# A graph attention kernel: prologue and V stage divided anew over four engines, with other load times and column sums

### What does this kernel compute?

```python
def layernorm(x): m, v = x.mean(-1), x.var(-1); return (x - m) / sqrt(v + 1e-5)

h = relu(layernorm(x))
Wh = h @ W                                         # 8192 x 64
e = leaky_relu((Wh @ a[:64]) + (Wh @ a[64:]).T, 0.2)   # 8192 x 8192
att = softmax(where(adj > 0, e, -9e15), axis=1)
x = x + elu(att @ Wh)

h = relu(layernorm(x))
agg = einsum('ji,jd->id', adj, h)                  # sums down the columns
x = x + relu(agg @ U.T / adj.sum(0)[:, None])
```

### What does the change do?

- The ring has 14 slots; x, hT and Wh lie one slot lower. There are 5 buffers of signs in place of 3.
- Prologue: GpSimd centres three groups of four and squares the last two, ScalarE squares the first two and W, and 13 of 16 copies of Wh are ScalarE's (VectorE kept 8 before, now 3). The first row of s is broadcast by four matmuls from s0 itself, without the four products on GpSimd. TensorE makes 50 and 16 transposes into a bank that nothing reads, around that of W.
- V stage: one buffer holds both factors. VectorE multiplies the first, GpSimd the second; one ScalarE operation stores both high parts and one VectorE operation both low parts. GpSimd makes no high or low parts. In units 1, 3, ... 13 ScalarE makes the sign that VectorE made.
- Loads 4 to 8 are issued at other places of GpSimd's program, load 8 among them instead of in its later loop.
- Four column-sum rounds stand ahead of unit 0 in place of three. The exponentials of alpha and beta come in unit 10 in place of 2; the steps after stripe 0 come at other units.

```diff
-SLOTS = 15
+SLOTS = 14
 LAG = US + 12
 HELD = NU - 3 * US
-SPARE = 7
+SPARE = 6
 SR = 4
 LAST_POST = {7: 2, 13: 5, 16: 6, 18: 7}
 V_CHUNKS = ((0, 4), (4, 8)) + tuple((8 * i, 8 * i + 8) for i in range(1, 8))
+V_UNITS = 14
+V_LOADS = {3: 4, 5: 5, 7: 6, 8: 7}
+V_SUMS = 4
+WH_ON_DVE = (0, 4, 8)
 EARLY = 9
 AHEAD = 19
+WARM = 50
+WARM2 = 16
+STEPS0 = {3: 2, 5: 3, 7: 5, 8: 6, 9: 7}
 WORDS = UNIT // 2
 PAIRS = UNIT // 256
-GB = 3
+GB = 5
...
+        def dve_signs(u):
+
+            return u >= V_UNITS or u % 2 == 0
+
+        def signs_made(u):
+
+            return sum(dve_signs(i) for i in range(u + 1))
...
             pool.memset(h2[:], HSCALE).then_inc(sem("i_h2"), 1)
             centred(1)
+            centred(2)
             pool.wait_ge(sem("x_landed2"), 16)
             pool.wait_ge(sem("x_landed3"), 16)
             load(0)
             centred(3)
-            for n in range(1, B):
-                load(n)
-
-
-            pool.wait_ge(sem("i_s"), 1)
-            for b in range(B):
-                pool.tensor_scalar(diag[:, b], identf[:], s0[:, b:b + 1], 1.0, ALU.mult,
-                                   ALU.mult).then_inc(sem("i_diag"), 1)
-
-            def v_product(c):
+            squared(2)
+            squared(3)
+            load(1)
+            load(2)
+            load(3)
+
+            def v_part(c):
+
                 lo, hi = V_CHUNKS[c]
                 if c >= 2:
-                    pool.wait_ge(sem("v_lo2"), c - 1)
-                pool.tensor_tensor(vt[c % 2][:, 1, 0:hi - lo, :], Wh[:, lo:hi, 0:D], columns(ev2, lo, hi, D),
+                    pool.wait_ge(sem("v_lo"), c - 1)
+                pool.tensor_tensor(vt[c % 2][:, 0:hi - lo, 1], Wh[:, lo:hi, 0:D], columns(ev[:, 1, :], lo, hi, D),
                                    ALU.mult).then_inc(sem("v_t2"), 1)
 
-            def v_low(c):
-                lo, hi = V_CHUNKS[c]
-                rest = vt[c % 2][:, 1, 0:hi - lo, :]
-                pool.wait_ge(sem("v_t2"), c + 1)
-                pool.wait_ge(sem("v_hi2"), c + 1)
-                pool.tensor_tensor(rest, rest, V[:, lo:hi, VP:VP + D], ALU.subtract).then_inc(sem("v_rest2"), 1)
-                pool.wait_ge(sem("v_rest2"), c + 1)
-                pool.tensor_scalar(V[:, lo:hi, VP + DX:VP + DX + D], rest, LOW, 1.0, ALU.mult,
-                                   ALU.mult).then_inc(sem("v_lo2"), 1)
-
             pool.wait_ge(sem("i_ev"), 1)
-            v_product(0)
             for c in range(NV):
-                if c + 1 < NV:
-                    v_product(c + 1)
-                v_low(c)
-                if c == 7:
-                    pool.wait_ge(sem("i_ps_hT"), 8)
-                    pool.wait_ge(sem("i_sq"), 4)
-                if c in (2, 3, 5, 7, 8):
-                    load({2: B, 3: B + 1, 5: B + 2, 7: B + 3, 8: B + 4}[c])
+                v_part(c)
+                n = V_LOADS.get(c)
+                if n is not None:
+                    if n == SPARE:
+                        pool.wait_ge(sem("i_ps_hT"), 8)
+                        pool.wait_ge(sem("i_sq_pool"), 2)
+                        pool.wait_ge(sem("i_sq_act"), 2)
+                    load(n)
+
             pool.wait_ge(sem("i_ps_Wh"), 16)
+            load(SPARE + 2)
...
+                if g < 2:
+                    need("i_sq_act", g + 1)
+                else:
+                    need("i_sq_pool", g - 1)
...
             Wh_out(0)
-            Wh_out(2)
             sum_sq(0)
-            Wh_out(4)
-
+
+            need("i_ps_UT")
+            dve.tensor_copy(UTx[0:D, 0:D], psL[0:D, 0, 0:D]).then_inc(sem("i_UT"), 1)
+            dve.tensor_copy(UTx[D:P, D:P], psL[D:P, 0, 0:D]).then_inc(sem("i_UT"), 1)
...
             sum_sq(1)
-            Wh_out(6)
+            Wh_out(4)
+            sum_sq(2)
             Wh_out(8)
-            sum_sq(2)
-            Wh_out(10)
             sum_sq(3)
-            need("i_ps_UT")
-            dve.tensor_copy(UTx[0:D, 0:D], psL[0:D, 0, 0:D]).then_inc(sem("i_UT"), 1)
-            dve.tensor_copy(UTx[D:P, D:P], psL[D:P, 0, 0:D]).then_inc(sem("i_UT"), 1)
-            Wh_out(12)
             need("i_sumsq", 4)
             dve.tensor_scalar(var0, var0, 1 / D, EPS, ALU.mult, ALU.add).then_inc(sem("i_var"), 1)
             need("i_var")
             rsqrt(rstd0, var0, total0, "i_rstd")
...
+                if not dve_signs(u):
+                    return
...
+            def v_part(c):
+
+                lo, hi = V_CHUNKS[c]
+                if c >= 2:
+                    need("v_lo", c - 1)
+                dve.tensor_tensor(vt[c % 2][:, 0:hi - lo, 0], Wh[:, lo:hi, 0:D], columns(ev[:, 0, :], lo, hi, D),
+                                  ALU.mult).then_inc(sem("v_t"), 1)
+
+            def v_low(c):
+
+                lo, hi = V_CHUNKS[c]
+                need("v_hi", c + 1)
+                need("v_t", c + 1)
+                need("v_t2", c + 1)
+                dve.scalar_tensor_tensor(out=Vn[:, lo:hi, :, DX:DX + D], in0=Vn[:, lo:hi, :, 0:D], scalar=-LOW,
+                                         in1=vt[c % 2][:, 0:hi - lo], op0=ALU.mult,
+                                         op1=ALU.add).then_inc(sem("v_lo"), 1)
...
+            need("i_rs")
+            dve.scalar_tensor_tensor(out=ev, in0=e12, scalar=g_inv, in1=rs.unsqueeze(1).broadcast_to([P, 2, NB]),
+                                     op0=ALU.mult, op1=ALU.mult).then_inc(sem("i_ev"), 1)
+            need("i_ev")
             v_part(0)
+            below(0)
             dve.tensor_scalar(te, e12, VMAX * LOW, None, ALU.mult).then_inc(sem("v_te"), 1)
-            below(0)
-            v_part(1)
+            masks(0)
             v_low(0)
             need("v_te")
             need("v_den_hi")
             dve.scalar_tensor_tensor(out=Vk[:, :, :, DX + D], in0=Vk[:, :, :, D], scalar=-LOW, in1=te, op0=ALU.mult,
                                      op1=ALU.add).then_inc(sem("v_den_lo"), 1)
-            masks(0)
+            need("i_ps_sT")
+            dve.tensor_copy(sT, psA[0:D, 3, 0:P]).then_inc(sem("i_sT"), 1)
+            v_part(1)
             below(1)
             v_low(1)
             for u in range(NU):
@@ -636,22 +643,20 @@
                     masks(u + 1)
                 if u + 2 < NU:
                     below(u + 2)
-                if u == 0:
-                    v_part(2)
-                if u % 2 == 0 and u // 2 + 2 < NV:
-                    v_low(u // 2 + 2)
-                if u % 2 == 1 and u // 2 + 3 < NV:
-                    v_part(u // 2 + 3)
+                if u // 2 + 2 < NV:
+                    (v_low if u % 2 else v_part)(u // 2 + 2)
...
+                if US <= u < 2 * US:
+                    post(0, STEPS0.get(u - US, -1) if u > US + 2 else -1)
+                elif u >= US:
                     post(u // US - 1, u % US)
...
             def wh_out(g):
+                if g in WH_ON_DVE:
+                    return
                 need("i_ps_Wh", g + 1)
                 act.activation(Wh[:, 4 * g:4 * g + 4, :].rearrange("p b n -> p (b n)"),
-                               psA[:, 1, 0:4 * (D + 2)], ACT.Copy).then_inc(sem("i_Wh_odd"), 1)
+                               psA[:, g % 2, 0:4 * (D + 2)], ACT.Copy).then_inc(sem("i_Wh_act"), 1)
 
             xg = x.rearrange("(g s p b) d -> g p s (b d)", p=P, g=4, b=B)
             with nc.allow_non_contiguous_dma(reason="128 numbers"):
                 act.dma_start(a12, a.rearrange("(t f) o -> f (t o)", t=2)).then_inc(sem("w_landed"), 16)
             for g in (1, 3):
                 act.dma_start(xs[:, 16 * g:16 * g + 16, :].rearrange("p (s b) d -> p s (b d)", b=B), xg[g]).then_inc(sem(f"x_landed{g}"), 16)
+            need("w_landed", 48)
+            act.activation(Wsq, Wx[0:D, 0:D], ACT.Square).then_inc(sem("i_Wsq"), 1)
+            need("i_xc_dve")
+            act.activation(sq[:, 0:16, :], xs[:, 0:16, :], ACT.Square).then_inc(sem("i_sq_act"), 1)
             for g in range(8):
 
                 need("i_ps_hT", g + 1)
                 act.activation(hT[:, 4 * g:4 * g + 4, :].rearrange("p b n -> p (b n)"), h_bank(g),
                                ACT.Relu).then_inc(sem("i_hT"), 1)
                 if g:
+                    wh_out(2 * g - 2)
                     wh_out(2 * g - 1)
-                if 1 <= g < 5:
-                    q, bl = g - 1, slice(16 * (g - 1), 16 * (g - 1) + 16)
-                    need(("i_xc_dve", "i_xc_pool")[q % 2], q // 2 + 1)
-                    act.activation(sq[:, bl, :], xs[:, bl, :], ACT.Square).then_inc(sem("i_sq"), 1)
+                if g == 1:
+                    need("i_xc_pool", 1)
+                    act.activation(sq[:, 16:32, :], xs[:, 16:32, :], ACT.Square).then_inc(sem("i_sq_act"), 1)
+            wh_out(14)
             wh_out(15)
...
+            def v_high(c):
+
+                lo, hi = V_CHUNKS[c]
+                need("v_t", c + 1)
+                need("v_t2", c + 1)
```

(141 more changed lines are left out.)

20 lines of the change are left out of this document (2 added, 18 removed).

### Where does the old version spend its time?

The page is one execution under the profiler, slowest core; times in us unless marked ns, Lnnn a source line. Parts: engine busy times, 40 slices in busy tenths (PEclk is TensorE's granted clock), DMA queues, the critical chain, the costliest instruction groups (busy, mean ns, idle before and its releaser), DMA issues.

```text
span 889.2 us, 33453 instructions
## 1 busy us (share of the span) xinstructions
PE 861.7 (97%) x14676; PEld 853.8 (96%) x14676; DVE 700.0 (79%) x1247; ACT 560.8 (63%) x996; POOL 305.0 (34%) x595
## 2 busy tenths in 40 slices
PE   5889999999999999999999999999999999999997
PEld 5789999999999999999999999999999999999996
DVE  6979788778787878778787877878787877878676
ACT  4478886766576666767576666757666676777101
POOL 3544434233241324233241323334231423332423
PEclk9699999999999999999999999999999999999999
DMA  7999999998889897988889698888889698820133
GB/s 139 113 130 108 118 115 121 113 101 101 85 103 94 96 105 85 103 85 103 86 105 105 83 106 93 94 85 102 91 100 106 74 102 86 91 32 8 45 71 84
DMA packets 53746, 83.77 MB, mean 94 GB/s; under 512 B 10656, under 2 KB 18912, under 8 KB 53600
## 3 DMA queue, kind: packets, MB, share of 16 engines
q0 software_dynamic: 33792, 67.11, 76.7%
q1 hardware_dynamic: 18608, 13.47, 5.4%
q10 hardware_dynamic: 1200, 1.05, 0.4%
HBM read 278.73 MB, written 4.23 MB: 318 GB/s over the span
## 4 chain that ended last, share of the span: by engine, by line
PE 86%; DVE 5%; ACT 3%; issue 1%; POOL 0%; POOLq 0%; DVEq 0%; ACTq 0%
PE psA L890 47%; PE psL L927 23%; PE psT L871 11%; PE psA L927 3%; ACT below L737 2%; DVE masks L555 1%; DVE masks L559 1%; DVE below L545 1%; PE psA L968 1%; DVE adj_ring L608 1%; ACT V L723 0%; DVE sums L571 0%; PE psT L959 0%; POOL p L313 0%; ACT att L748 0%
## 5 line engine op out<-in xcount | busy, mean ns | idle before, releaser
L737 ACT ACTIVATE below<-s_rows,t_column 128x512 int8<-128x512 f32 x767 | 483.2, 720 | 62.0 <-DVE masks L555 61.8
L890 PE MATMUL psA<-V,masks 128*128 128x130 f16 x8192 | 508.3, 221 | 7.1 <-DVE masks L555 6.5
L890 PEld LDWEIGHTS psA<-V,masks 128*128 128x128 fp8e4 x8192 | 476.5, 98 | 8.6 <-issue 5.8
L927 PE MATMUL psL<-h,adj_ring 128*128 128x129 f16 x3712 | 248.3, 220 | 0.2 <-DVE sums L571 0.2
L571 DVE TENSOR_TENSOR sums<-sums,psL 128x516 f32<-128x516 f32 x216 | 149.2, 691 | 125.5 <-issue 113.2
L927 PEld LDWEIGHTS psL<-h,adj_ring 128*128 128x128 fp8e4 x3712 | 219.6, 98 | 0.6 <-issue 0.3
L555 DVE TENSOR_TENSOR masks<-psT,below 128x1024 uint16<-128x1024 uint16 x256 | 175.3, 685 | 16.2 <-PE psT L871 5.9
L559 DVE TENSOR_TENSOR masks<-psT,masks 128x1024 uint16<-128x1024 uint16 x256 | 177.1, 692 | 8.9
L871 PE MATMUL psT<-ident,adj_ring 128*128 128x128 bf16 x2048 | 157.1, 220 | 0.0
L545 DVE TENSOR_SCALAR below<-s_rows,neg_t_column 128x512 int8<-128x512 f32 x257 | 137.3, 534 | 0.0
L871 PEld LDWEIGHTS psT<-ident,adj_ring 128*128 128x128 bf16 x2048 | 125.8, 98 | 0.2
(11 more groups left out here) (132 smaller groups left out, 429.1 us busy)
## 6 DMA issues: line engine op xcount, KB each, us to landing
adj_ring<-adj POOLq DMA_DIRECT2D x64, 1024.0 KB, 13.9
s_rows<-s_dram SPq DMA_DIRECT2D x15, 256.0 KB, 6.1
xb<-x SPq DMA_DIRECT2D x16, 128.0 KB, 2.6
x_dram<-xb SPq DMA_DIRECT2D x16, 128.0 KB, 5.7
out<-adj_ring SPq DMA_DIRECT2D x8, 256.0 KB, 2.6
adj_ring<-x SPq DMA_DIRECT2D x2, 512.0 KB, 5.7
adj_ring<-x ACTq DMA_DIRECT2D x2, 512.0 KB, 6.1
adj_ring<-L_gnn_W SPq DMA_DIRECT2D x2, 16.0 KB, 4.6
```

Source lines behind the costliest of these rows:

```text
L737: last = act.activation(G[:, u % GB, q, :, l], srow[:, u // US % SR, :], ACT.Sign, bias=tcol[:, tile:tile + 1])
L890: last = pe.matmul(psA[:, b, VW * k:VW * k + VW], mask[:, q, b * P:b * P + P, l], V[:, tile, VP * k:VP * k + VW], start=(c == 0 and q == 0 ...
L927: last = pe.matmul(sum_bank(v, i)[:, HW * t:HW * t + HW], ring[:, start:start + P], h2[:, s % 3, b, 0:HW], start=(t == 0 and b == 0), stop ...
```

### How fast was the old version?

| | |
|---|---|
| median of 3 runs | 890.36 us |
| profiled execution | 891.05 us, span 889.2 us |
| granted TensorE clock, mean | 0.988 |
| busy | PE 861.7, DVE 700.0, ACT 560.8, POOL 305.0 us |
| PE busy in 20-30, 30-40, 40-50, 50-60, 60-70 us | 6.16, 9.54, 9.08, 7.25, 10.00 us |
| granted clock in the same five windows | 0.94, 0.50, 0.87, 0.83, 1.00 |
| PE busy in 130-140 us and in 200-300 us | 10.00 and 100.00 us |
| DVE busy in 60-70, 70-80, 80-90 us | 9.90, 9.63, 9.61 us |
| chain that ended last, by engine | PE 86%, DVE 5%, ACT 3% |
| V stage, DVE `v_low` L616, `v_part` L608 | x9 mean 1037 ns, x9 mean 928 ns |
| V stage, ACT `v_high` L721, L723 | x9 mean 568 ns, x9 mean 577 ns |
| V stage, POOL L276, L284, L286 | x9 means 1000, 1192, 687 ns |
| PE, one unit of this stage (L890 x32 1.81, L871 x8 0.45) | 2.26 us |
| PE, one column-sum round (L857 x16), full clock | 1.09 us |
| queue of the loads of adj, 0-130 us | 11.87 MB |
| loads of adj, issue to landing | min 12.7, median 13.9, max 33.2 us |

### Faster or slower?

Change in run time: -1.1%.

The changed kernel takes 879.95 us (median of 4, 879.65 to 879.97) against 890.12 us (median of 4) for the kernel before: ratio 0.9885, interval 0.9873 to 0.9897. The profiled execution took 879.95 us, its span is 877.9 us (889.2 us before), the mean granted clock 0.993 (0.988). The kernel before does not take the same time in every run (889.6 to 891.2 us here), and its profiled execution, at 891.05 us, is one of the longer: the two spans differ by 11.3 us, the medians by 10.2 us.

The account below looks back on a forecast made before the run. TensorE is busy without a gap from about unit 28, so only its earlier waits count. Gains of 2.2 + 1.1 + 5 + 0.7 = 9.0 us give a forecast of 881.4 us, range 877.5 to 885.5.

Parts of the forecast that it names:

- the start: Prologue up to unit 0: unit 0 starts at about 38.3 us instead of 40.53 us, a gain of 2.2 us.
- the V stage with its moved round: Units 0 to 16: the new order takes 5 us off, the column-sum round moved forward saves 1.1 us.
- what lies behind unit 16: Units 16 to 28: another 0.7 us comes off.
- The t column: Prologue: ready about 2.5 us sooner than 29.6 us, as copies of Wh and a centring leave DVE.
- the first row of s: Prologue: without four diagonal products on GpSimd (1.43 us), it can start near 30 us instead of 33.74 us.
- the column sums: Ahead of unit 0: 64 matmuls take about 7 us, where 48 took 5.28 us at half clock.
- The waits: V stage: much of the loss is ScalarE waiting 5.55 and 2.93 us and TensorE 2.75 us before unit 3.
- That ScalarE would become as busy as TensorE: V stage: ScalarE has about 5.5 us of work for two units, so not all 8 us come back.
- The round moved ahead of unit 0: Fourth column-sum round, taken out of the V stage: saves 1.1 us later.
- The way to the other side: V stage: double-width v_low takes 3 us under GpSimd's traffic, DVE sets the pace, about 893 us; slower: 0.03.
- One slot less: Loads: the one for unit 28 lands near 95 us, some 10 us before needed, so this should cost nothing.

### Why was the prediction right, and which of its steps were wrong?

The forecast was 881.4 us (877.5 to 885.5) with 0.95 on faster; 879.95 us was measured. Direction and size held, but the sum came out close by errors that cancel in part, which is luck: the start was put at 2.2 us and gave 6.5 us between the two profiled executions (5.0 us against one of the old prologue whose t column came earlier), the V stage with its moved round was put at 6.1 us and gave 4.5 us, and what lies behind unit 16 was put at 0.7 us and gave 0.3 us.

**The main cause.** TensorE bounds the kernel once it runs without a gap, so what it waited or ran at half clock before unit 16 came off one for one: unit 16 starts 11.0 us sooner and the span is 11.3 us shorter. The start of unit 0 moved from 40.53 to 34.02 us, the 16 units after it from 50.43 to 45.97 us. Some 1.5 us of this is not the change: with nothing but the exponentials of alpha and beta moved in the kernel before, its untouched prologue had the t column at 28.09 in place of 29.59 us and unit 0 at 39.04 us. That fits the medians, which differ by 10.2 us and not by 11.3 us. With the old prologue put back in front of the new V stage the kernel took 883.24 us and unit 0 started at 38.15 us, with 44.99 us from unit 0 to unit 16: the V stage's gain stands behind another prologue, and the new prologue is worth 4.1 us of start (38.15 to 34.02 us) and 3.3 us of the kernel's time.

**The prologue, undersized, and the step that failed was the clock.** The t column was forecast 2.5 us sooner, and the first row of s, whose four products (1.43 us on GpSimd) left the path, at 30 us, 3.7 us sooner. Against the execution of the old prologue with the early t column they came 2.0 us and 3.7 us sooner (28.09 to 26.06 us and 32.25 to 28.55 us), so this held. But the column sums were forecast at half clock, about 7 us for 64 matmuls, and that was to cancel much of it. They took 4.38 us, and these 2.6 us are nearly all of the difference between 2.2 and 5.0 us. The price was right and its condition wrong: with the diagonal products put back on GpSimd TensorE worked 0.54 us between 26 and 27 us, where a kernel with the first two matmuls of the s row in that place worked 0.90 us, the granted clock fell at 27 us to 0.50 (1.2 GHz), the same 64 matmuls took 6.99 us, unit 0 started at 39.62 us and the kernel took 884.29 us. In the changed kernel the clock stayed at 1.00 (2.4 GHz) from 19 us to about 32 us; before, it fell at 29 us, while TensorE stood idle for 2.6 us. That the work put into the gap is what keeps the clock up is shown by this one pair of traces; it is not the whole of it. Behind the whole old prologue, with 2.87 us of idle TensorE, the clock fell at 30 us but was back at 33 us, and 64 column-sum matmuls took 4.17 us. The Trainium skill, "TensorE: Matmul & The Clock Gate", section "Part 1: The HAM clock gate", describes these two states, half rate when idle and full rate when busy. The traces agree on the two rates, with 110 ns and 61 ns a column-sum matmul (5.28 us for 48, 3.89 us for 64), but not always on idleness: see the next paragraph.

**The clock is not all won.** It fell in the changed kernel too, at about 32 us, under the column sums with TensorE busy in every microsecond from 27 us on, and unit 0 takes 3.67 us in place of 1.98 us. Three rounds ahead of unit 0 in place of four left it so (3.65 us). What pulls it down there, the narrow matmuls or the waits ahead of them, no run separates. The 66 warming transposes don't matter: without them the kernel took 879.20 us.

**The V stage, oversized.** The waits were found rightly. Moving alpha and beta to unit 10 in the old kernel alone gave 2.4 us (887.21 us) and brought unit 3 back to full clock. That ScalarE would become as busy as TensorE, so that not all came back, held as well: it is 93% busy, with 5.4 us for two units (4.40 us of signs and 1.05 us of high parts). What was not in the sum: units 0 and 1 at half clock (3.67 and 2.25 us, before 2.95 and 1.98 us) and 1.7 us of waits for low parts after the last column sums. The round moved ahead of unit 0, put at 1.1 us, is worth nothing in the end: with it left in the stage, unit 0 started 0.8 us sooner, the stage took 0.6 us longer and the kernel 880.23 us. Handing VectorE's second signs to ScalarE is worth 1.1 us from unit 2 to unit 16 (39.07 us with them back on VectorE, 37.98 us without) and 0.7 us of the kernel's time (880.62 us), though the intervals of the two kernels overlap.

**Behind unit 16.** The 0.7 us were there, and more: unit 28 starts 27.82 us after unit 16 in place of 28.92 us. But TensorE then stands 0.75 us before the second layer's first part, for GpSimd's h, which it did not before; 0.3 us is left.

**The way to the other side did not come.** It was that low parts of double width would take 3 us beside GpSimd. They take 1.22 us, while GpSimd's own work in this stage fell from 22.8 to 10.0 us, and what is left of it waits for the low parts and starts behind them. Before, VectorE's operations were longer: 1049 ns on average for half the width, and 958 ns for a product that now takes 683 ns. The Trainium skill, "SBUF — State Buffer", section "SBUF: two separate sides", says that a VectorE operation with two inputs in that memory and a GpSimd operation that reads it lock each other out of a shared pair of ports. In the kernel before, such a product took 1.65 us at 63 us and at 75 us beside GpSimd, against 0.68 us at 81 us, where GpSimd stood still; this agrees. Moving alpha and beta gives 2.5 us of the stage and the signs 1.1 us; how the rest divides between this, the double-width operations and the five sign buffers was read from the traces and not run apart.

**Loads.** One slot less and the later issue cost nothing, as forecast: TensorE waited for no load of adj.

### What carries over to other kernels?

Where a stage runs just ahead of a saturated TensorE, count its waits twice: once as time, and once for the clock that the next few microseconds are granted; four small products put back in the way there cost 4.3 us here, and the column sums behind them alone grew by 2.6 us at half clock. Don't expect a gain from filling a wait as such: neither 66 warming transposes nor a round of column sums moved ahead changed the time measurably. Before you ask whether VectorE or GpSimd should do a piece of work, look at how much longer VectorE's operations are while GpSimd runs (1.65 against 0.68 us here). Read the rows of a kernel's start from more than one execution where you can: the same prologue put unit 0 at 40.53 us in one and at 39.04 us in another. A small operation with a wait of its own in front of a busy engine's long queue, as alpha and beta were, is worth moving before anything is rewritten.

### What did the runs show of the hardware?

- The clock can fall while TensorE is busy with 64-column weights and one-column data: in the changed kernel the granted clock is 1.00 in the window from 30 to 32 us and 0.52 from 32 to 34 us, with TensorE busy all of both. The second window holds the last 1.3 us of those matmuls and eight transposes.

```profile
30.00:32.00 2.00, 2.00 (x38) 2.00 (x37) 1.96 (x5) 2.00 (x5) 0.71 (x1) 1.00 1.05 106
32.00:34.00 2.00, 2.00 (x22) 1.99 (x21) 2.00 (x5) 1.94 (x4) 0.77 (x1) 0.52 1.06 113
```

- In the first 14 us the rows can run at half speed without the granted clock saying so: eight fp32 transposes took 1.97 us in the kernel before and 1.09 us behind the warming ones, at 1.00 in both.
- When TensorE's work gets faster differs between executions: the first eight Wh products after 14 us took 2.10 us in the kernel before, 1.14 us in the same kernel with only alpha and beta moved, and 1.14 us in the old prologue with the new V stage. The t column stood at 29.59, 28.09 and 28.11 us. Of the difference in the two profiled starts 1.5 us is this and not the change.
